# Issuing the first weight fetch and row loads of an expert stage in the stage before it, and moving half of a shared expert's first product into the attention

**Profile.** How to read it: one execution, slowest core, us unless ns; L and a number is a source line. 1 busy time by engine, 2 the same in 40 slices (tenths; PEclk the granted TensorE clock), 3 DMA queues, 4 the chain that set the end, 5 groups by cost and what they waited for, 6 DMA issues and landing times. The chain is left out here.

```text
span 1096.1 us, 23438 instructions
## 1 busy us (share of the span) xinstructions
PE 938.4 (86%) x7994; PEld 796.3 (73%) x7995; DVE 569.0 (52%) x1668; ACT 447.9 (41%) x1008; POOL 344.8 (31%) x368
## 2 busy tenths in 40 slices
PE   7999999967889868888837999997999597999990
PEld 5677777756778768877737999995788474888870
DVE  2655556655778876888730000001578541555555
ACT  2545445532777756777602111111444130333320
POOL 3122111001344554455840111111126650344440
PEclk9999999989898888889758999997999798999995
DMA  7098999105243552345119654513343221344428
GB/s 231 9 329 291 415 424 424 84 5 124 89 123 88 136 141 60 87 136 140 52 36 329 210 177 168 185 58 111 124 160 136 88 87 39 118 124 132 125 96 311
DMA packets 80099, 169.93 MB, mean 155 GB/s; under 512 B 10385, under 2 KB 55714, under 8 KB 73858
## 3 DMA queue, kind: packets, MB, share of 16 engines
q1 hardware_dynamic: 63616, 91.05, 27.1%
q0 software_dynamic: 13632, 73.37, 17.4%
q10 hardware_dynamic: 2754, 4.22, 1.1%
HBM read 83.72 MB, written 84.89 MB: 154 GB/s over the span
## 5 line engine op out<-in xcount | busy, mean ns | idle before, releaser
L1533 POOL DMA_INDIRECT ys<-r_all,to x85 | 81.5, 959 | 268.9 <-DVE r_all L1496 160.3
L1455 PE MATMUL bank<-w_all,r_all 128*128 x616 | 146.9, 380 | 0.0
L913 ACT ACTIVATE r_all<-bank,r_all 128x256 f32<-128x256 f32 x256 | 108.9, 482 | 63.9 <-DVE r_all L964 62.5
L1455 PEld LDWEIGHTS bank<-w_all,r_all 128*128 128x128 f32 x616 | 110.6, 190 | 12.1 <-issue 0.4
L804 PE MATMUL bank<-ident,r_all 128*128 128x128 f32 x512 | 90.5, 305 | 4.3 <-issue 4.3
L1496 DVE COPY r_all<-bank 128x256 f32<-128x256 f32 x23 | 9.8, 425 | 162.1 <-PE bank L1455 162.1
L964 DVE TENSOR_REDUCE r_all<-bank 128x2 f32<-128x512 f32 x128 | 86.1, 680 | 10.7 <-PE bank L794 10.2
L1421 PE MATMUL bank<-r_all,w_all 128*128 128x128 f32 x736 | 87.4, 278 | 4.8 <-DMA w_all<-in_w 4.8
L1421 PEld LDWEIGHTS bank<-r_all,w_all 128*128 128x128 f32 x736 | 85.4, 194 | 5.2 <-issue 5.1
L970 POOL TENSOR_TENSOR r_all<-r_all 128x512 f16<-128x512 f32 x64 | 75.7, 1184 | 40.9 <-ACT r_all L920 40.8
L920 ACT COPY r_all<-bank 128x512 f32<-128x512 f32 x128 | 76.0, 594 | 23.0 <-PE bank L804 22.6
(11 more groups left out here) (198 smaller groups left out, 1780.1 us busy)
## 6 DMA issues: line engine op xcount, KB each, us to landing
zs<-z_all POOLq DMA_DIRECT2D x15, 2304.0 KB, 21.7
w_all<-in_w SPq DMA_DIRECT2D x31, 1024.0 KB, 5.0
zs<-z_all POOLq DMA_DIRECT2D x8, 2112.0 KB, 17.3
r_all<-zs SPq DMA_DIRECT2D x62, 144.0 KB, 2.1
w_all<-in_ew SPq DMA_DIRECT2D x12, 640.0 KB, 5.2
w_all<-k_parts SPq DMA_DIRECT2D x16, 384.0 KB, 4.7
q_parts<-w_all SPq DMA_DIRECT2D x24, 128.0 KB, 2.4
k_parts<-w_all SPq DMA_DIRECT2D x8, 384.0 KB, 2.6
```

Of the source, the lines that this page charges most:

```text
L913: ins = act.activation(p[:, h % 2, q, :], s_ps[h % 2][:, q * S:(q + 1) * S], ACT.Exp, bias=nmax[:, h % 2, q:q + 1])
L1455: ins = pe.matmul(y_ps[p][:, 0:D], hT[:, p, i, :], w2[:, bass.ds(e * (MK * D) + i * D, D)], start=(i == 0), stop=(i == MK - 1))
L1533: pool.indirect_dma_start(ys, bass.IndirectOffsetOnAxis(m["to"][:, j:j + 1], 0), y[:, u, :], None).then_inc(y_out[u], 16)
```

**Timings so far.**

| what | before |
|---|---|
| median of 3 runs | 1099.58 us |
| the profiled execution | 1097.86 us |
| its span | 1096.1 us |
| TensorE matmul busy | 938.4 us (86%) |
| VectorE busy | 569.0 us (52%) |
| ScalarE busy | 447.9 us (41%) |
| TensorE busy from 567 to 583 us (end of route 0, start of expert stage 0) | 1.78 of 16.00 us, granted clock 0.50 |
| from 583 to 600 us (expert stage 0) | 17.00 of 17.00 us, clock 0.93, transfers busy 0.97 |
| from 857 to 873 us (end of the second cross attention) | 5.43 of 16.00 us, clock 0.65 |
| from 873 to 892.5 us (route 1, first products) | 19.50 of 19.50 us, clock 0.85 |
| from 892.5 to 920 us (route 1, second products) | 26.96 of 27.50 us, clock 1.00 |
| from 920 to 926 us (start of expert stage 1) | 0.83 of 6.00 us |

**Computes.**

```python
# layer 0: one expert of 8 for each token, hidden width 1024
logits = xf @ gate_w + gate_b
one_hot = jax.nn.one_hot(jnp.argmax(logits, axis=-1), 8)
h = jax.nn.gelu(jnp.einsum('td,edh->teh', xf, w1), approximate=True)
y = jnp.einsum('teh,ehd->ted', h, w2)
out = jnp.einsum('te,ted->td', one_hot, y)

# layer 1: cross attention, then three experts of 15 for each token, hidden width 256
x = x + xattn(layernorm(x), ctx)
xt = layernorm(x).reshape(n, d)
shared = jax.nn.relu(xt @ sW1 + sb1) @ sW2 + sb2
probs = jax.nn.softmax(xt @ router_W + router_b, axis=-1)
top_p, top_i = jax.lax.top_k(probs, 3)
h = jax.nn.relu(jnp.einsum('nd,edh->neh', xt, eW1) + eb1)
ye = jnp.einsum('neh,ehd->ned', h, eW2) + eb2
routed = jnp.einsum('ned,ne->nd', ye, cw)     # cw: top_p at top_i
return x + shared + routed
```

**Modification.** The route of layer 0 now issues some transfers of the expert stage behind it. SyncE waits until the table `owner` is written, reads its first entry, and fetches the weights of tile 0. ScalarE waits until `row` is written and all scatters have landed, reads four entries, and issues the row loads of tiles 0 to 3. The expert stage itself issues only the fetches of tiles 1 to 3 before it goes on as before.

In layer 1 the first product of the shared expert and its rectification are now functions of their own. Those of batches 0 and 1 run at the end of turn 7 of `cross1`, those of batches 2 and 3 at the end of turn 8, in the PSUM banks of the projections, which are no longer in use there. The route does batches 4 and 5 ahead of the ranks and 6 and 7 behind the counts.

```diff
@@ -203,6 +203,7 @@
...
         self_attention()
+        m["m0_z_in"], m["r0_table"] = [sem(f"m0_z_in{i}") for i in range(U)], sem("r0_table")
         route(nc, a, m, 0)
@@ -1229,6 +1230,28 @@
...
+def shared_h(pe, m, b, bank):
+    _, h_full, h_ready = m["shared"]
+    w = ffn1_buffers(m)
+    if b >= 2:
+        pe.wait_ge(h_ready, b - 1)
+    for i in range(KD):
+        for k in range(KD):
+            ins = pe.matmul(bank[:, i * S:(i + 1) * S], w["sw1"][:, k, i * P:(i + 1) * P],
+                            w["x3T"][:, k, b * S:(b + 1) * S], start=(k == 0), stop=(k == KD - 1))
+    ins.then_inc(h_full, 1)
+def shared_relu(act, m, b, bank):
+    shT, h_full, h_ready = m["shared"]
+    act.wait_ge(h_full, b + 1)
+    for i in range(KD):
+        ins = act.activation(shT[:, b, i, :], bank[:, i * S:(i + 1) * S], ACT.Relu, bias=ffn1_buffers(m)["sb1"][:, i:i + 1])
+    ins.then_inc(h_ready, 1)
 def route(nc, a, m, which):
@@ -1241,6 +1264,8 @@
...
     cv = Carve(m["r"], m["RW"])
+    if which == 0:
+        first_z, first_w1 = cv.take(P, U, ZW0), m["w1"][:, 0:KD * HID0]
     mask, _, steps, jx = (v[:, :] for v in m["route"][which])
@@ -1250,20 +1275,12 @@
...
         sw1, sw2, sb1, x3T, cs = w["sw1"], w["sw2"], w["sb1"], w["x3T"], w["carve"]
-        shT, b2, cwT = cs.take(P, B, KD, S), cs.take(E1 + 1, D), cs.take(E1 + 1, NT, P)
-        assert cs.at <= m["W1WORDS"] - 1400
-        h_full, h_ready, cw_full, cwT_ready, y_full, y_added, b2_in = (m["sem"]("s1_" + t) for t in (
-            "h_full", "h_ready", "cw_full", "cwT_ready", "y_full", "y_added", "b2_in"))
+        shT, h_full, h_ready = m["shared"]
+        b2, cwT = cs.take(E1 + 1, D), cs.take(E1 + 1, NT, P)
+        assert cs.at <= m["shared_at"]
+        cw_full, cwT_ready, y_full, y_added, b2_in = (m["sem"]("s1_" + t) for t in (
+            "cw_full", "cwT_ready", "y_full", "y_added", "b2_in"))
         ps, x = m["psum"], m["x"]
-    def shared_h(pe, b):
-        if b >= 2:
-            pe.wait_ge(h_ready, b - 1)
-        for i in range(KD):
-            for k in range(KD):
-                ins = pe.matmul(ps[2 + b % 2][:, i * S:(i + 1) * S], sw1[:, k, i * P:(i + 1) * P],
-                                x3T[:, k, b * S:(b + 1) * S], start=(k == 0), stop=(k == KD - 1))
-        ins.then_inc(h_full, 1)
@@ -1274,15 +1291,15 @@
...
             if which == 1:
-                for b in range(4):
-                    shared_h(pe, b)
+                for b in (4, 5):
+                    shared_h(pe, m, b, ps[2 + b % 2])
             pe_ranks(pe, r, m, nth, *last, ranks)
...
             if which == 1:
-                for b in range(4, B):
-                    shared_h(pe, b)
+                for b in (6, 7):
+                    shared_h(pe, m, b, ps[2 + b % 2])
                 pe.wait_ge(r["slots_ready"], nth + 1)
@@ -1321,12 +1338,16 @@
...
             own_step(dve, r, dve.tensor_copy(m["owner"][:, 0:tiles], own_f))
+            if which == 0:
+                dve.nop().then_inc(m["r0_table"], 1)
             own_step(dve, r, dve.tensor_scalar(padded, padded, -1.0, float(NT), ALU.mult, ALU.add))
...
             own_step(dve, r, dve.tensor_copy(m["row"][:, 0:tiles], row_f))
+            if which == 0:
+                dve.nop().then_inc(m["r0_table"], 1)
             if which == 1:
@@ -1336,16 +1357,29 @@
...
                 act_exp(act, r, nth, last[1] - last[0])
-                for b in range(B):
-                    act.wait_ge(h_full, b + 1)
-                    for i in range(KD):
-                        ins = act.activation(shT[:, b, i, :], ps[2 + b % 2][:, i * S:(i + 1) * S], ACT.Relu,
-                                             bias=sb1[:, i:i + 1])
-                    ins.then_inc(h_ready, 1)
+                for b in range(4, B):
+                    shared_relu(act, m, b, ps[2 + b % 2])
                 for j in range(4):
...
                        .then_inc(cwT_ready, 1)
+        if which == 0:
+            @block.sync
+            def _(sp):
+                sp.wait_ge(m["r0_table"], 1)
+                e = nc.values_load_multi_w_load_instructions(m["owner"][0:1, 0:1], engines=[mybir.EngineType.SP],
+                                                             min_val=0, max_val=E - 1)[1]
+                sp.dma_start(first_w1, a["w1"][bass.ds(e[0], 1)].rearrange("o p n -> (o p) n")).then_inc(m["w1_in"][0][0], 16)
+            @block.scalar
+            def _(act):
+                act.wait_ge(m["r0_table"], 2)
+                row = nc.values_load_multi_w_load_instructions(m["row"][0:1, 0:U], engines=[mybir.EngineType.Activation],
+                                                               min_val=0, max_val=E * NT * P)[1]
+                act.wait_ge(r["sent"], 16 * NT)
+                for u in range(U):
+                    act.dma_start(first_z[:, u, :], m["zs0"][bass.ds(row[u], P), :]).then_inc(m["m0_z_in"][u], 16)
@@ -1377,7 +1411,7 @@
...
     assert cv.at <= MOE_WORDS
-    z_in = [sem(tag + f"z_in{i}") for i in range(U)]
+    z_in = [sem(tag + f"z_in{i}") for i in range(U)] if which else m["m0_z_in"]
     y_out = [sem(tag + f"y_out{i}") for i in range(U)]
@@ -1573,13 +1607,14 @@
...
                 sp.dma_start(b1T.rearrange("p e k -> p (e k)"), a["eb1T"]).then_inc(m["we_in"], 16)
-            row = tile_rows(mybir.EngineType.SP, 0, U)
-            for j in range(U):
-                load(sp, row[j], j)
+            if which == 1:
+                row = tile_rows(mybir.EngineType.SP, 0, U)
+                for j in range(U):
+                    load(sp, row[j], j)
             if which == 0:
-                e = owners(mybir.EngineType.SP, 0, U)
-                for j in range(U):
-                    fetch_w1(sp, e[j], j)
+                e = owners(mybir.EngineType.SP, 1, U - 1)
+                for j in range(1, U):
+                    fetch_w1(sp, e[j - 1], j)
                 for j in range(-1, tiles - AHEAD):
@@ -1707,6 +1742,10 @@
...
     sw1, sw2, sb1, x3T, cv = w["sw1"], w["sw2"], w["sb1"], w["x3T"], w["carve"]
+    at = cv.at
+    cv.at = m["shared_at"] = m["W1WORDS"] - 1400 - B * KD * S
+    m["shared"] = cv.take(P, B, KD, S), m["sem"]("s1_h_full"), m["sem"]("s1_h_ready")
+    cv.at, cv.words = at, m["shared_at"]
     got = Carve(m["r"], m["RW"]).take(P, NT, D)
@@ -1782,6 +1821,12 @@
...
             ins.then_inc(att_job, 1)
+        if b >= B - 1:
+            if b == B - 1:
+                pe.wait_ge(w_in, 48)
+                pe.wait_ge(kvq_act, 3 * B)
+            for i in range(2):
+                shared_h(pe, m, 2 * (b - B + 1) + i, (kq_ps, xy_ps)[i])
         if first:
@@ -1822,6 +1867,10 @@
...
             act.copy(v[:, :, 0:D], vl_ps[:, :].rearrange("p (q d) -> p q d", q=QT)).then_inc(v_ready, 1)
+        if b >= B - 1:
+            act.wait_ge(w_in, 48)
+            for i in range(2):
+                shared_relu(act, m, 2 * (b - B + 1) + i, (kq_ps, xy_ps)[i])
...
         f, t = b + 1, b - 1
```

**Effect.** The kernel now needs 0.8% less time.

The changed kernel took 1092.37 us (median of 4 runs, 1088.57 to 1093.66) against 1099.51 us for the kernel before on the same chip: a ratio of 0.992, interval 0.9897 to 0.9943, that is 6.3 to 11.3 us. The profiled execution took 1088.57 us, the lowest of its four.

The account below looks back on a forecast made before the run. The prediction took TensorE to bound the kernel through most of its span. Gains of 3 us (first expert stage) and 7 us (second part) sum to 10 us, from 1099.6 to 1089.6 us, range 1083.5 to 1095.5.

Parts of the forecast that it names:

- the first term: First expert stage after route 0: early transfers bring its first product forward, a gain of 3 us.
- Early issue: First expert stage: fetch leaves near 571, barrier opens near 575, first product at 579 to 580 instead of 582.57.
- Two batches into the wait for the normalized rows: Second cross attention: two batches (3.6 us) fit into the 5.48 us in which TensorE waits.
- Two batches behind the last logits: Before 873.00, where TensorE stood still for 4.41 us; ACT's rectification may lengthen that stage by 0.5 to 1 us.
- Four batches in place of eight in the route: Route of layer 1: four batches take 7 to 8 us; transposes and second products start about 8 us earlier.
- Net of the second part: Attention end and route of layer 1: moving four batches out of the route nets 7 us.
- Both gains reach the end: Both expert stages: TensorE leads without waits for transfers, so the 3 and 7 us reach the end.
- The strongest way to a slower kernel: Both parts: early fetch delays scatters and rows, longer issue holds barrier, added work delays route; about 1104 us, slower 0.03.

**Why the prediction was right, and where its terms were off.**

The main cause of the measured outcome is that four batches of the shared expert's first product left the route of layer 1 for places where TensorE stood still. With only this part of the change the kernel took 0.9923 of the time before (0.9898 to 0.9949), about 8.5 us of 1101 us less. The early issue in the route of layer 0 alone gave 0.9971 (0.9948 to 0.9995), 3.2 us by the times and 2.0 us in its trace. The whole change gave 0.992 (0.9897 to 0.9943), and 0.9892 (0.9859 to 0.9924) when run again.

The forecast was 3 + 7 = 10 us, 1089.6 us. In the first trace of the change the first term was 1.1 us and the second 7.9, 9.0 together; in the second trace 1.0 and 6.1, 7.1 together. That the forecast lay within 3 us of the medians is in part luck: the first term was too large by about 2 us, and the second was added up with a saving and a price that were both too small. Point by point:

- Early issue, forecast 3 us. The mechanism was right: with ScalarE issuing the four row loads, the barrier opens later and TensorE reads the experts of its tiles behind it. The size was too large. The forecast had the barrier open near 575 us; TensorE's first read came 8.7 us after the counts of the route, which is 576.0 us on the scale of before. Measured from the counts of the route, the first product started at 13.37 us in place of 15.29, a gain of 1.9 us. The step that failed was placing it at 579 to 580 us: it ran at 579.15 us, but in an execution that was already 1.5 us ahead at the counts, so 580.65 us on the scale of before. The chain in the changed kernel is: ScalarE's issues take 2.27 us and end at 573.95, TensorE's first read starts at 574.5, its transposes at 577.46, although the rows were there by 574.87. With the row loads put back behind the barrier and only the weight fetch kept early, the first read came 4.7 us after the counts, as in the kernel before, and the first product at 10.66 us. So issuing the rows early took back 2.7 us of what the early fetch gave, in that trace.
- Lower clock, not in the forecast. The first product of 32 matmuls took 5.94 us in place of 5.15, so at the second expert's product 1.1 us of the 1.9 were left. This is no price of the early issue: the same 32 matmuls took 4.93 us with the early issue alone and 6.41 us with the moved products alone, against 3.74 us for the next 32. Over eight traces they took 5.66 to 6.41 us in the four with all four batches moved and 4.87 to 5.15 us in the four others, though the moved work comes 280 us later. Why is open. The Trainium skill, "TensorE: Matmul & The Clock Gate", section "What's actually happening", says that how many matmuls run at the lower of the two clock levels varies from run to run of one kernel. The two traces of the change agree in one place, where the product of probabilities and values of batch 7 took 3.38 us in one and 1.99 us in the other; these 32 matmuls took 5.94 and 5.97 us in them.
- Two batches into the wait for the normalized rows, forecast free: right. They took 3.95 us in the profiled execution and 3.62 us in three others, inside a wait of 5.48 us. The transposes behind came 7.65 us after the last attention product, 7.47 before, and 7.48 us in the second trace of the change, where the clock was 1.00 around them.
- Two batches behind the last logits, forecast to lengthen that stage by 0.5 to 1 us: 0.9 us in the first trace of the change, 2.1 us in the second. They ran 5.39 us at a mean clock of 0.68 in the first and 5.89 us at 0.62 in the second, where a pair at full clock takes 3.6 us. The forecast took the lengthening from ScalarE's rectification and put nothing for the lower clock.
- Four batches in place of eight in the route, forecast to take 7 to 8 us and so to bring the transposes of the gates about 8 us forward. The first half was right: the four take 3.69 and 3.70 us, 7.4 together. The saving was under-sized: from the start of route 1 to those transposes it was 17.8 us and became 8.3, so 9.5 us less. The forecast's own rows give this, as eight batches took 10.07 and 7.15 us, 17.2 together, and 17.2 less 7 to 8 is 9 to 10. The route no longer begins at a low clock. Where the batches stand matters for that: four batches at the head of the route took 10.07 us before, 8.54 us with one pair in the wait of the attention alone, and 7.14 us with one pair directly ahead of the route alone, where TensorE was busy 3.32, 2.87 and 7.27 of the 8.50 us just ahead.
- Net of the second part, forecast 7 us: 8.5 us at the first tile of expert stage 1 and 7.9 us at its last store; 7.4 and 6.1 us when the change was traced again. The term was right within its spread, by a saving that was too small and a lengthening that was too small as well. The pairs aren't worth the same sum alone and together: with the pair in the wait alone the first tile of expert stage 1 came 5.3 us earlier, with the pair behind the logits alone 4.1 us, with both 7.4 to 8.5.
- Both gains reach the end: right in the main. From the first store of expert stage 0 to its last it is 151.64 us with and without the change. Within expert stage 1 the second gain shrank by 0.6 us in the first trace and by 1.2 us in the second. In the profiled execution 1.9 us went in the attention ahead of the moved work, in its first 34 us, some 70 us before the first moved instruction, where one product of probabilities and values took 2.98 us and 1.90 us in the kernel before. Over eight traces this attention took 102.6 to 104.6 us, from its first product to its last product of probabilities and values, in the four with all four batches moved, and 102.2 to 102.3 us in the four others. That the change has a part in it is neither shown nor excluded.

The strongest way to a slower kernel, that early transfers would delay the last scatters and the rows, did not happen in any size that mattered: the first row was in use at 574.87 us, 9.1 us after the counts, against 575.89 us and 8.6 us before. So the rows were some 0.5 us later against the counts, and TensorE came later still. The other parts of that way did come, at a smaller price: the longer issue held the barrier by 4.0 us (first read at 8.7 us in place of 4.7), and the work behind the last logits began the route 0.9 to 2.1 us later. The row loads did slow down: their median from issue to landing was 3.0 us with the change, 2.6 us with the early fetch alone and 2.2 us before.

What stays open is the whole gain to better than about 3 us, since the two comparisons give 6.3 to 11.3 and 8.4 to 15.5 us, and whether the row loads should stay where they are. Their 3 us are in the traces, but the medians (1088.49 us with the row loads put back, 1089.18 us with the change) don't tell the kernels apart.

**What to carry to other kernels.**

Work that is independent of what a stage waits for is worth most in that wait: two batches put there cost nothing (the transposes behind came 7.48 us after the last attention product in the second trace, 7.47 before). Work placed directly ahead of the next stage lets TensorE enter it at a higher clock (four batches at the head of the route took 7.14 us in place of 10.07), but it runs at the lower clock itself and lengthened its own stage by 0.9 to 2.1 us. A transfer that is issued ahead of a barrier is free only if the issuing engine isn't the last to reach the barrier: with one fetch by an idle queue TensorE's first read came 4.7 us after the counts, as before; with four loads of 2.27 us of issue beside it, 8.7 us. When a wait for a transfer goes, look at what the engine has to do behind the barrier in any case (here 3.0 us from the first table read to the first matmul), since that ends the wait next.

**What the runs showed of the hardware.**

A read of one stretch of an on-chip table into the registers of an engine took 0.27 to 0.70 us, and TensorE's two such reads for six owners, with the checks between them, held its first matmul back for 3.0 us (574.5 to 577.46).

The same instructions up to the first changed work took 565.8 to 570.3 us up to the counts in eight executions of these kernels, at a mean granted clock of 0.87 to 0.89 from 200 to 567 us. This spread of 4.5 us is larger than the early issue is worth, and is why its worth is read from stretches between two instructions rather than from spans.
